# A graph network's sheaf pass: operands kept in PSUM, and vectors written after their last reader

## What was changed

The temporaries of the sheaf step get a second home: coefficients, inverse norms, half of the normalised vectors, one set of products, the rotations and a message term lie in two banks of PSUM (`in_psum`). Nearly every two-operand operation of VectorE then has one operand in PSUM and one in SBUF; the squares and the products of base vectors still have both in SBUF. The parameters are read from TensorE's own PSUM result (`raw=parP`) for one of two operands, so TensorE waits for `par_read` before it writes the next ones. The message is summed up term by term with one PSUM term, where four products were held before. Both halves now share one PSUM tile for the sums (`sums[0]`), and the sums of a group wait until those of the group before are added. ScalarE writes a group's vectors after `sides_taken`, which VectorE raises in the first of the four `prod` operations, in place of `msg_ready`. The transposed rows of the layer norm go through `mixA` in place of `mixB`. The fallback path for other graphs, which does not run here, keeps its temporaries in SBUF.

```diff
+        class Scratch:
+            def __init__(self, coefs, inverse, ve, ue, taken, turns, term):
+                self.coefs, self.inverse, self.ve, self.ue = coefs, inverse, ve, ue
+                self.taken, self.turns, self.term = taken, turns, term
+        def shaped(t, a, *dims):
+            size = 1
+            for n in dims:
+                size *= n
+            names = "abcd"[:len(dims)]
+            return t[:, a:a + size].rearrange(f"p ({' '.join(names)}) -> p {' '.join(names)}", **dict(zip(names, dims)))
+        in_sbuf = Scratch(sc[0], sc[1], vecN[:, 0:UT, :, :], vecN[:, UT:2 * UT, :, :], vecB[:, :, 2:4, :], rot,
+                          work[:, UT * C:2 * UT * C])
+        in_psum = Scratch(shaped(mixB, 0, 2 * UT, D), shaped(mixB, 64, 2 * UT, D), shaped(mixB, 128, UT, D, D),
+                          vecN[:, UT:2 * UT, :, :], shaped(mixB, 256, 2 * UT, 2, D), shaped(mixB, 384, UT, D, D),
+                          psA[:, 512:1024])
...
-                        held(act, act_turns, (msg_ready[vec.h], vec.pairs(2)))
+                        held(act, act_turns, (sides_taken, vec.nth(NCH + 1)))
                         parameters(vec.nth(NCH + 1), vec.h, parP, 2 * UT)
...
             def turn_h3(j, B):
-                node_T(3, j, "ln", B.hrow, C, "ln_T", mixB)
+                node_T(3, j, "ln", B.hrow, C, "ln_T", mixA if B.fast else mixB)
...
                     if vec:
+                        held(pe, pe_turns, (par_read, vec.nth(1 + NCH)))
                         parameters(vec.nth(NCH + 1))
                     if add:
                         held(pe, pe_turns, (msg_ready[add.h], add.pairs(3)))
-                        group_sums(SHEAF, add, msg[add.h], C)
+                        held(pe, pe_turns, (added[1 - add.h], add.scaled(4, (add.c + 1) // 2 + 1 + NPAIR * SHEAF)))
+                        group_sums(SHEAF, add, msg[add.h], C, sums[0])
                     if hid:
...
+            def sheaf(vec, mes, adding=None, tiles=UT, scratch=in_sbuf, raw=None):
+                S = 2 * tiles
+                spare_ = diag[:, 0:S, :]
+                coefs, inverse = scratch.coefs[:, 0:S, :], scratch.inverse[:, 0:S, :]
+                vecA_, vecB_, taken = vecA[:, 0:S, :, :], vecB[:, 0:S, 0:2, :], scratch.taken[:, 0:S, :, :]
+                ve, ue = scratch.ve[:, 0:tiles, :, :], scratch.ue[:, 0:tiles, :, :]
+                prod_, turns = prod[:, 0:tiles, :, :, :], scratch.turns[:, 0:tiles, :, :]
+                width = tiles * C
+                total = work[:, 0:width]
+                term = scratch.term[:, 0:width]
                 if vec:
                     nv, hv = vec
-                    p, t = par[hv][:, 0:sides_, :], vecs[hv][:, 0:sides_, :, :]
+                    p, t = par[hv][:, 0:S, :], vecs[hv][:, 0:S, :, :]
+                    q = p if raw is None else raw
                     base, other = t[:, :, 0:4:3, :], t[:, :, 4:6, :]
                 if mes:
                     n, h, xs_, out_, done = mes
                     dve.wait_ge(norm_ready, n)
-                    ch.add(v.reciprocal(flat(sc_[1]), flat(sc_[2])))
+                    ch.add(v.reciprocal(inverse, sc[2][:, 0:S, :]))
                     ms = ch.value()
                 if vec:
                     dve.wait_ge(par_copied, nv)
-                    tt(sc_[0][:, :, 0:2], p[:, :, 1:3], along(p[:, :, 5], 2, 2), ALU.mult)
-                    ch.add(tt(sc_[0][:, :, 2], p[:, :, 2], p[:, :, 0], ALU.mult))
+                    tt(coefs[:, :, 0:2], q[:, :, 1:3], along(p[:, :, 5], 2, 2), ALU.mult)
+                    ch.add(tt(coefs[:, :, 2], q[:, :, 2], p[:, :, 0], ALU.mult))
                     vs = ch.value()
                 if mes:
+                    sides = vecs[h][:, 0:S, 0:D, :].rearrange("p (t s) v k -> p t s v k", s=2)
+                    scales = inverse.rearrange("p (t s) v -> p t s v", s=2)
                     dve.wait_ge(dve_chain, ms)
-                    ch.add(tt(vecN_[:, :, :, :], vecs[h][:, 0:sides_, 0:D, :], along(sc_[1][:, :, :], 3, D), ALU.mult))
+                    tt(ve, sides[:, :, 0, :, :], along(scales[:, :, 0, :], 3, D), ALU.mult)
+                    ch.add(tt(ue, sides[:, :, 1, :, :], along(scales[:, :, 1, :], 3, D), ALU.mult))
                     ms = ch.value()
                 if vec:
                     dve.wait_ge(dve_chain, vs)
-                    tt(t[:, :, 5, 0], sc_[0][:, :, 2], p[:, :, 1], ALU.subtract)
-                    ch.add(tt(t[:, :, 3, 1], sc_[0][:, :, 1], p[:, :, 4], ALU.subtract))
+                    tt(t[:, :, 5, 0], coefs[:, :, 2], p[:, :, 1], ALU.subtract)
+                    ch.add(tt(t[:, :, 3, 1], coefs[:, :, 1], p[:, :, 4], ALU.subtract))
                     vs = ch.value()
                 if mes:
-                    sides = vecN_[:, :, :, :].rearrange("p (t s) v k -> p t s v k", s=2)
                     dve.wait_ge(dve_chain, ms)
-                    for a in range(D):
-                        last = tt(prod_[:, :, a, :, :], along(sides[:, :, 0, a, :], 2, D), sides[:, :, 1, :, :],
-                                  ALU.mult)
+                    tt(prod_[:, :, 0, :, :], along(ve[:, :, 0, :], 2, D), ue, ALU.mult).then_inc(sides_taken, 1)
+                    for a in range(1, D):
+                        last = tt(prod_[:, :, a, :, :], along(ve[:, :, a, :], 2, D), ue, ALU.mult)
                     ch.add(last)
                     ms = ch.value()
                 if vec:
                     dve.wait_ge(dve_chain, vs)
-                    ch.add(tt(sc_[0][:, :, 3], t[:, :, 3, 1], p[:, :, 0], ALU.mult))
+                    ch.add(tt(spare_[:, :, 0], q[:, :, 0], t[:, :, 3, 1], ALU.mult))
                     vs = ch.value()
                 if mes:
                     dve.wait_ge(dve_chain, ms)
-                    ch.add(dot(rot_[:, :, :, :].rearrange("p t a b -> p (t a b)"),
+                    ch.add(dot(turns.rearrange("p t a b -> p (t a b)"),
                                prod_[:, :, :, :, :].rearrange("p t a b k -> p (t a b) k")))
                     ms = ch.value()
-                    low, high = (work[:, k * 2 * half_:(k + 1) * 2 * half_] for k in range(2))
-                    products = [t_[:, c:c + half_].rearrange("p (t a g) -> p t a g", a=D, g=H)
-                                for t_, c in ((low, 0), (low, half_), (high, 0), (high, half_))]
-                    def product(b):
-                        return tt(products[b], along(rot_[:, :, :, b], 3, H),
+                    def product(b, place):
+                        return tt(place.rearrange("p (t a g) -> p t a g", a=D, g=H), along(turns[:, :, :, b], 3, H),
                                   along(xs_[:, :, b * H:(b + 1) * H], 2, D), ALU.mult)
+                    def gather_term(to):
+                        return tt(to, term, total, ALU.add)
                 if vec:
                     dve.wait_ge(dve_chain, vs)
-                    ch.add(tt(sc_[0][:, :, 1], sc_[0][:, :, 0], sc_[0][:, :, 3], ALU.subtract))
+                    ch.add(tt(coefs[:, :, 1], coefs[:, :, 0], spare_[:, :, 0], ALU.subtract))
                     vs = ch.value()
                 if mes:
                     dve.wait_ge(dve_chain, ms)
-                    product(0)
+                    product(0, total)
                 if vec:
                     dve.wait_ge(dve_chain, vs)
-                    ch.add(tt(t[:, :, 3, 0], sc_[0][:, :, 1], p[:, :, 3], ALU.subtract))
+                    ch.add(tt(t[:, :, 3, 0], coefs[:, :, 1], p[:, :, 3], ALU.subtract))
                     vs = ch.value()
                 if mes:
-                    product(1)
+                    ch.add(product(1, term))
+                    ms = ch.value()
                 if vec:
                     dve.wait_ge(dve_chain, vs)
-                    tt(vecA_[:, :, 0:2, :], base, base, ALU.mult)
+                    tt(vecA_[:, :, 0:2, :], base, base, ALU.mult).then_inc(par_read, 1)
                     ch.add(tt(vecA_[:, :, 2:4, :], base, other, ALU.mult))
                     vs = ch.value()
                 if mes:
-                    product(2)
-                if vec:
-                    dve.wait_ge(dve_chain, vs)
-                    ch.add(dot(flat(sc_[0]), vecA_[:, :, :, :].rearrange("p x v k -> p (x v) k")))
-                    vs = ch.value()
-                if mes:
-                    ch.add(product(3))
+                    dve.wait_ge(dve_chain, ms)
+                    ch.add(gather_term(total))
                     ms = ch.value()
                 if vec:
                     dve.wait_ge(dve_chain, vs)
-                    tt(vecB_[:, :, 0:2, :], other, along(sc_[0][:, :, 0:2], 3, D), ALU.mult)
-                    ch.add(tt(vecB_[:, :, 2:4, :], base, along(sc_[0][:, :, 2:4], 3, D), ALU.mult))
+                    ch.add(dot(coefs.rearrange("p x k -> p (x k)"), vecA_.rearrange("p x v k -> p (x v) k")))
                     vs = ch.value()
                 if mes:
                     dve.wait_ge(dve_chain, ms)
```

(40 more changed lines are left out.)

## The computation

```python
xi, xj = xf[col], xf[row]
Fve = _householder(_mlp(concatenate([xi, xj]), ...))   # Q of a QR, signs fixed
Fue = _householder(_mlp(concatenate([xj, xi]), ...))
msg = einsum('eka,ekb,ebh->eah', Fve, Fue, xj.reshape(-1, 4, 16))
msg = msg * (dis[col] * dis[row])[:, None, None]
agg = segment_sum(msg.reshape(-1, 64), col)
lap = elu(agg.reshape(n, 4, 16))
out = (coeff * xr - lap).reshape(n, 64)
```

## Where the time went without the edit

| | |
|---|---|
| median of 3 runs | 11288.0 us (11281.27 to 11293.76) |
| the profiled execution's own time | 11290.51 us |
| its span in the profile | 11288.7 us |
| GpSimd busy | 8387.7 us (74%) |
| TensorE busy | 5983.2 us (53%) |
| VectorE busy | 4639.1 us (41%) |
| ScalarE busy | 2107.0 us (19%) |
| the chain that ended last | GpSimd 70%, issue 25% |

### One profiled run, no edit

How to read it: one execution, slowest core, us unless ns; L and a number is a source line. 1 busy time by engine, 2 the same in 40 slices (tenths; PEclk the granted TensorE clock), 3 DMA queues, 4 the chain that set the end, 5 groups by cost and what they waited for, 6 DMA issues and landing times.

```text
span 11288.7 us, 119494 instructions
## 1 busy us (share of the span) xinstructions
PE 5983.2 (53%) x29884; PEld 4881.3 (43%) x29884; DVE 4639.1 (41%) x10987; ACT 2107.0 (19%) x5704; POOL 8387.7 (74%) x8331
## 2 busy tenths in 40 slices
PE   3555554445555555666666665344444445555556
PEld 3444444434444444555455454333333333333334
DVE  5444444313333335788888887122222222222222
ACT  1000000000000003566666665000000001111111
POOL 5777777677777775888888886777777767777775
PEclk8666666566666665555555555556566556665666
DMA  4111111112222221111111111111111111111111
GB/s 53 30 30 30 30 29 30 31 55 58 58 58 58 58 58 34 36 37 37 37 37 37 37 36 31 27 29 28 29 28 29 28 29 34 33 33 33 33 33 37
DMA packets 573183, 420.37 MB, mean 37 GB/s; under 512 B 399785, under 2 KB 439533, under 8 KB 572989
## 3 DMA queue, kind: packets, MB, share of 16 engines
q0 software_dynamic: 266240, 354.95, 13.0%
q1 hardware_dynamic: 293741, 60.29, 2.7%
q10 hardware_dynamic: 13008, 3.28, 0.2%
HBM read 386.36 MB, written 31.53 MB: 37 GB/s over the span
## 4 chain that ended last, share of the span: by engine, by line
POOL 70%; issue 25%; PE 2%; DVE 2%; DMA 0%; POOLq 0%; ACT 0%; DVEq 0%; SPq 0%; ACTq 0%
POOL ringS L784 35%; POOL dstI L784 18%; POOL srcI L784 17%; PE psA L1134 1%; PE psB L1134 1%; PE psC L1134 0%; DVE work L1484 0%; DVE onehot L1484 0%; PE psD L1134 0%; POOLq L336 0%; DVEq L2057 0%; POOLq L826 0%; ACT acc L835 0%; POOLq L335 0%; DVE srcI L1484 0%
## 5 line engine op out<-in xcount | busy, mean ns | idle before, releaser
L784 POOL DMA_INDIRECT ringS<-tab_h,ixS x3328 | 3143.3, 944 | 1233.2 <-issue 1019.7
L1134 PE MATMUL psA<-onehot,msg 128*64 128x128 f32 x6656 | 1492.3, 418 | 1019.1 <-DVE onehot L1484 825.6
L1134 PE MATMUL psA<-onehot,ringS 128*65 128x128 f32 (+2 forms) x4992 | 1119.8, 417 | 1674.7 <-DMA ringS<-tab_h,ixS 976.2
L1484 DVE TENSOR_TENSOR acc<-acc,psA 64x128 f32 (+2 forms) x1040 | 293.7, 282 | 4157.9 <-PE psA L1134 4140.5
L784 POOL DMA_INDIRECT srcI<-tab_h,ixS x1664 | 1575.8, 947 | 507.1 <-issue 506.8
L784 POOL DMA_INDIRECT dstI<-tab_h,ixS x1664 | 1573.6, 946 | 507.1 <-issue 506.8
L1134 PEld LDWEIGHTS psA<-onehot,msg 128*64 128x64 f32 x6656 | 1347.5, 225 | 1274.6 <-issue 1262.8
L1134 PEld LDWEIGHTS psA<-onehot,ringS 128*65 128x65 f32 (+2 forms) x4992 | 1027.6, 258 | 1745.7 <-issue 1745.7
L784 POOL DMA_INDIRECT ringS<-tab_sheaf,ixS x832 | 1046.9, 1258 | 334.5 <-issue 253.2
L1484 DVE TENSOR_TENSOR onehot<-psD,rel 128x1024 f32<-128x1024 f32 x832 | 1015.0, 1220 | 251.1 <-issue 251.1
L1134 PE MATMUL psA<-onehot,srcI 128*65 128x128 f32 (+2 forms) x2496 | 558.8, 416 | 772.8 <-DVE onehot L1484 530.7
(11 more groups left out here) (227 smaller groups left out, 8493.9 us busy)
## 6 DMA issues: line engine op xcount, KB each, us to landing
ringS<-tab_h,ixS POOLq DMA_INDIRECT x3328
srcI<-tab_h,ixS POOLq DMA_INDIRECT x1664
dstI<-tab_h,ixS POOLq DMA_INDIRECT x1664
ringS<-tab_sheaf,ixS POOLq DMA_INDIRECT x832
attr<-in_edge_attr SPq DMA_DIRECT2D x207, 64.0 KB
srcI<-tab_sheaf,ixS POOLq DMA_INDIRECT x416
dstI<-tab_sheaf,ixS POOLq DMA_INDIRECT x416
tab_h<-srcI SPq DMA_DIRECT2D x25, 256.0 KB
```

What stands on the lines that cost most here:

```text
L784: pool.indirect_dma_start(slot, None, table[:, :], bass.IndirectOffsetOnAxis(ap=index, axis=0))\
L1134: return nc.tensor.matmul(out_, lhsT, rhs, start=start, stop=stop)
L1484: return v.tensor_tensor(out_, a, b, op)
```

## Expected

GpSimd bounds the sheaf pass before, VectorE after: 10.2 us work, 0.15 normalising, waits of 0.85 and 0.5 make 11.7 us a group, 0.75 less; over 208 groups 11288 - 156 = 11132, rounded to 11130 us, range 11050 to 11215.

## On the chip

The kernel now needs 1.2% less time.

The changed kernel takes 11149.09 us (11144.55 to 11167.66), the kernel before in the same series 11290.88 us: a ratio of 0.9877, with a 95% interval of 0.986 to 0.9894, or 142 us less. The prediction was 11130 us.

The account below looks back on a forecast made before the run.

Parts of the forecast that it names:

- GpSimd set the pace before, at 12.4 us a group: Sheaf pass before the change: GpSimd's gather issues set the pace, 1.55 us a gather, 12.4 us for a group of eight.
- The issue would fall to 0.98 us and GpSimd's pace to 10.2 us: Sheaf pass: mean gather issue falls from 1.25 to about 0.98 us, so GpSimd's pace becomes 8 x (0.98 + 0.30) = 10.2 us.
- What holds an issue: A 2.77 us gather issue over SBUF tile additions: VectorE keeps GpSimd off SBUF while both its operands come from there.
- VectorE comes next, at 11.7 us a group: Sheaf pass after the change: VectorE's work and remaining waits make 11.7 us a group, over 208 groups.
- 0.75 us forecast: Sheaf pass: saving per group against the kernel before, for 156 us over 208 groups.
- The waits left to VectorE: VectorE's sheaf waits after the change: 0.85 us a group for copied parameters and 0.5 for the exponential.
- VectorE's work would grow by 0.15 us: VectorE's work in a sheaf group stays 10.2 us, plus 0.15 us for normalising the vectors in two operations.
- The earlier permission to ScalarE is worth little: Sheaf step: ScalarE's earlier permission gains little, as it copies parameters only behind the previous group's square root and 1.04 us ReLU.
- The way to a slower kernel: Alternating multiply/add through one PSUM term and held parameter matmuls stretch VectorE's step to 12.8 us, for 11370 us; slower: 0.08.

## Review

### Why the prediction held in its total, and where its steps missed

The main cause is that VectorE's operations with both operands in SBUF held up GpSimd's issuing of gathers, which set the pace of the sheaf pass. With one operand in PSUM, the mean issue fell from 1.26 to 0.95 us. With everything else of the change kept and only the operands put back into SBUF, the issue took 1.30 us and the kernel 11346.74 us, 198 us more than the 11149.09 us of the change.

The Trainium skill, page "SBUF — State Buffer", section "SBUF: two separate sides", says that VectorE and GpSimd share a pair of SBUF ports as an exclusive lock, which whichever starts first holds for its whole instruction, and that a VectorE operation with two SBUF inputs takes it against a GpSimd operation that reads SBUF. The trace agrees that such operations hold up GpSimd: with the operands in SBUF an issue of usually 0.94 us took 2.77 us and ended 0.82 us behind the last of a row of them. It differs in two points, and there the measurement decides: that issue stayed held through several instructions and not one, and a VectorE addition that began 0.12 us into an issue was not held up, but took its usual 0.68 us.

Point by point:

- **GpSimd set the pace before, at 12.4 us a group.** Right: it waited for nothing but its own 0.30 us ahead of each issue. After the change it waits for VectorE's messages, for a free ring buffer.
- **The issue would fall to 0.98 us and GpSimd's pace to 10.2 us.** Right, at 0.95 and 10.0 us.
- **What holds an issue.** The forecast read the long issue as lying over the additions of one SBUF tile to another. That is too narrow. VectorE's other operations on two SBUF operands hold it as well. With only the message term back in SBUF, so that all three additions had two SBUF operands, the kernel took 11145.94 us and an issue 0.965 us. With only the term in PSUM it took 11193.89 us and an issue 1.12 us. What mostly counts is how long a run of such operations goes on without one that reads PSUM or a single operand.
- **VectorE comes next, at 11.7 us a group.** Right that it comes next, wrong that one size holds for all groups. About 28 groups run before the layer's node work begins; they went from 12.4 to 10.2 us, three times the 0.75 us forecast. The other 180 went from 12.5 to 12.07 us, or 0.47 us. The errors nearly cancelled: 62 + 85 = 147 us against 156.
- **The waits left to VectorE.** The term that was mis-sized: 0.85 us for parameters and 0.5 for the exponential were allowed. In the steady part the parameters took 0.95 us a group (78.8 over 83) and the exponential 0.29, but all idle time came to 1.9 us (1000 - 841 us busy, over 83 groups). Another 0.36 us lay ahead of the reciprocal of the norms, which the forecast had put at nothing. The reason given for the wait for parameters, ScalarE's square root and ReLU ahead of their copy, covers only part of it: once in eight groups TensorE stands 5.4 to 6.4 us for ScalarE's copy of a node chunk, and VectorE then waits 4.3 us for parameters, 43 of the 78.8 us. The kernel before had such a wait of 4.4 us as often, 44 of its 90.3 us, so it could have been read ahead of the change. With that copy one step earlier the group took 11.73 us and the kernel 11077.08 us, beside 11311.43 us for the kernel before in the same series.
- **VectorE's work would grow by 0.15 us.** It did not: it is busy 10.1 us a group, as before (841.22 us over 83 and 812.75 over 80).
- **The earlier permission to ScalarE is worth little.** Right: with ScalarE waiting for the finished messages again, as before the change, the kernel took 11145.14 us.
- **The way to a slower kernel.** It was to be a VectorE step stretched by the alternating multiply and add and by later parameter matmuls. VectorE's busy time did not grow. But with the operands back in SBUF the rest of the change made the kernel 52 us slower than before, by a longer mean issue (1.30 us instead of 1.26); which part of it does that, and whether by longer runs of two-SBUF operations, was not isolated.

That VectorE limits the steady groups was tried as well: with one of four message terms left out, which took 1.0 us a group off its busy time, they took 11.36 us instead of 12.07 and the kernel 11000.68 us, beside 11311.43 us for the kernel before in the same series. That 0.3 us came back as idle time shows that VectorE is not alone on the path; what else stands there is open.

### What to carry to other kernels

When indirect gathers are issued by GpSimd, look at which VectorE operations lie under the long issues, and at how many with two SBUF operands follow one another; an operand in PSUM, or a one-operand operation between them, breaks the run, and a few breaks brought three quarters of the gain here. Once the issuer is free, price the gain stage by stage: where other work joins the loop, another wait is already close behind. A wait that is to stay should be split before it is priced: an average per group can hide one long stall in eight groups that has a cause of its own.

### What the runs showed that was not expected

- An issue is let through, in most cases, only where a run of two-SBUF operations ends. In 1,000 us of the kernel before, 305 of 639 issues took over 1.0 us; 228 of these ended 0.81 to 0.83 us behind the end of the unbroken run in which they had begun, and with everything back in SBUF 278 of 345 did. The other 77 of the kernel before ended earlier, nearly all of them 0.82 us behind an operation within a run, and 67 of its 334 shorter issues began within a run and were not held, over half of them at an operation of only 16 elements, so the rule has exceptions that no run here explains. An issue begun 0.12 us ahead of a 0.68 us addition took the usual 0.94 us. The cost is not in proportion to the time of such operations: one term in PSUM took the mean issue from 1.30 to 1.12 us, everything but the term to 0.965, and all of it to 0.95.
- An operand in PSUM costs VectorE nothing here. The product of 512 elements took 685 ns from SBUF alone, and 689 ns with one operand in PSUM and its result there; the addition took 680 and 681 ns. The Trainium skill, page "VectorE: DVE Perf Modes", section "The perf-mode tier table", puts an fp32 operation on two tensors at the same single rate for SBUF and for PSUM, and these durations agree. The rows of 5500 to 6500 us, of the kernel before and of the one after:

```profile
L1484 DVE TENSOR_TENSOR work<-rot,ringS 128x512 f32<-128x512 f32 x160 | 109.5, 685 | 0.0
L1484 DVE TENSOR_TENSOR work<-work 128x512 f32<-128x512 f32 x160 | 108.9, 680 | 0.0
```

```profile
L1511 DVE TENSOR_TENSOR work<-psA,work 128x512 f32<-128x512 f32 x166 | 113.1, 681 | 0.0
...
L1511 DVE TENSOR_TENSOR psA<-psB,ringS 128x512 f32<-128x512 f32 x123 | 84.8, 689 | 0.0
```
